# Early sums in two tables of their own, streamed later into a fifth part of each row

### What is the reference?

```python
# first layer: sum the edges' rows at both ends, a small MLP, residual, norm
agg = zeros(N, 64).at[src].add(edge_attr)
agg = agg.at[dst].add(edge_attr)
h = relu(concat([x, agg]) @ W1 + b1)
x = layernorm(x + h @ W2 + b2)
# second layer: a message per edge from the row of its destination
q, k, v = per_head(x, Wq), per_head(x, Wk), per_head(x, Wv)
alpha = (q[dst] * k[dst]).sum(-1) / sqrt(16) * (w2 * w)
out = segment_sum(alpha * v[dst], src, N)
x = layernorm(x + out)
```

### Which lines change?

Two contiguous tables `early[0]` and `early[1]` of one 64-float row per node are added. The first 4 steps (SHARED) scatter both lists into `early[0]`, the second list after the first has landed, while `early[1]` is being zeroed; steps 4 to 31 scatter by source into `early[0]` and by destination into `early[1]`; later steps scatter into the rows of `table`, which have five parts now: centred row, `x + b2`, early sums, sums by source, sums by destination. Parts 3 and 4 are zeroed in 24 pieces during steps 8 to 31. The rows are made from step 48 (FROM) on, two batches a step, each with two loads of early sums more; VectorE adds the early sums with a reduction over a pair. `acc` is zeroed from step 32 on, in 22 pieces. The second stage adds three parts instead of two. Some buffers (`attr`, `left`, `payd`, `zeros`) now lie inside `held`, and `x_in`, `x_b` inside `node_rows`. W1 is loaded in its own order in one transfer, as the parts of a row changed places.

```diff
@@ -32,6 +32,9 @@
 BEHIND = 4
 AHEAD = 2
 EPS = 1e-5
+SHARED = 4
+EARLY = 32
+FROM = 48
 
 
 def build(nc, x, src, dst, edge_attr, edge_w, edge_w2, W1, b1, W2, b2, Wq, Wk, Wv, out):
...
@@ -57,17 +60,21 @@
     assert SB % 4 == 1 and BEHIND == 4 and HELD % 16 == 0
 
 
-    ROW = 4 * F
+
+    ROW = 5 * F
     RP = 792
     NT = P * RP
     assert NT >= N + SPARE and (NT - N) % 32 == 0 and RP % 4 == 0
-    ZW = 9 * F
+    ZW = 18 * F
+    ZEROED = EARLY - 2 * SHARED
     PIECES = SB // 4 - 2
-    assert RP * F % (4 * ZW) == 0 and RP * F // (4 * ZW) == PIECES
+    assert RP * F % (4 * ZW) == 0 and RP * F // (2 * ZW) == PIECES and RP % ZEROED == 0
+    assert 2 * (SB - FROM) == SB + 1 and SHARED == 4 and EARLY % 4 == 0 and FROM % 4 == 0
     BLOCKS = G * (G + 1) // 2
 
     table = nc.dram_tensor("table", (NT, ROW), F32).ap()
     sums = table.rearrange("n (s f) -> (n s) f", f=F)
+    early = [nc.dram_tensor(f"early_{c}", (NT, F), F32).ap() for c in "sd"]
     acc = nc.dram_tensor("acc", (NT, F), F32).ap()
     x1 = nc.dram_tensor("x1", (N, F), F32).ap()
     same_kept = nc.dram_tensor("same_kept", ((SB + 1) * P, BLOCKS * P), BF16).ap()
...
@@ -101,8 +108,8 @@
 
     def x_place(k):
         if is_tail(k):
-            return table[P * COLS:N, :].rearrange("(p j) w -> p j w", p=REST)[:, :, 2 * F:4 * F]
-        return table[0:P * COLS, :].rearrange("(p j) w -> p j w", p=P)[:, bass.ds(k * J, J), 2 * F:4 * F]
+            return table[P * COLS:N, :].rearrange("(p j) w -> p j w", p=REST)[:, :, 0:3 * F]
+        return table[0:P * COLS, :].rearrange("(p j) w -> p j w", p=P)[:, bass.ds(k * J, J), 0:3 * F]
 
     def last_size(f):
         if isinstance(f, int) and f >= CH:
...
@@ -255,7 +266,8 @@
             eng.wait_ge(chain[0]["scatter"], 16 * (TL + 1))
             eng.wait_ge(chain[1]["scatter"], 16 * (TL + 1))
             for s in range(2):
-                eng.wait_ge(x_stored[s], 16 * ((SB - s) // 2 + 1))
+                eng.wait_ge(x_stored[s], 16 * (SB - FROM))
+            eng.wait_ge(S["acc_zeroed"], 16 * PIECES)
 
 
         def quads_before(k):
...
@@ -289,19 +301,23 @@
         @block.sync
         def _(sp):
 
-            def clear_sums(quarter):
-                place = table.rearrange("(p r) w -> p r w", p=P)[:, quarter * RP // 4:(quarter + 1) * RP // 4, 0:2 * F]
-                sp.dma_start(place, zeros[:, 0:2 * F].unsqueeze(1).to_broadcast([P, RP // 4, 2 * F])).then_inc(
+            def clear_early(c, first, runs):
+                place = early[c].rearrange("n f -> (n f)").rearrange("(p r w) -> p r w", p=P, w=ZW)
+                sp.dma_start(place[:, first:first + runs, :],
+                             zeros[:, :].unsqueeze(1).to_broadcast([P, runs, ZW])).then_inc(
+                                 S["early_d_zeroed" if c else "early_s_zeroed"], 16)
+
+            def clear_sums(piece):
+                n = RP // ZEROED
+                place = table.rearrange("(p r) w -> p r w", p=P)[:, bass.ds(piece * n, n), 3 * F:5 * F]
+                sp.dma_start(place, zeros[:, 0:2 * F].unsqueeze(1).to_broadcast([P, n, 2 * F])).then_inc(
                     S["sums_zeroed"], 16)
 
             def clear_acc(piece):
                 place = acc.rearrange("n f -> (n f)").rearrange("(p r w) -> p r w", p=P, w=ZW)
-                sp.dma_start(place[:, bass.ds(piece * 4, 4), :],
-                             zeros[:, :].unsqueeze(1).to_broadcast([P, 4, ZW])).then_inc(S["acc_zeroed"], 16)
-
-            sp.wait_ge(S["zero_made"], 1)
-            clear_sums(0)
-            clear_sums(1)
+                sp.dma_start(place[:, bass.ds(piece * 2, 2), :],
+                             zeros[:, :].unsqueeze(1).to_broadcast([P, 2, ZW])).then_inc(S["acc_zeroed"], 16)
+
             for of, a in ((idx_i[0], src), (idx_i[1], dst), (ew, edge_w), (ew2, edge_w2)):
                 for n, lo, hi in ((P, 0, T), (P, T, TL), (TAIL, TL, TL + 1)):
                     sp.dma_start(of[0:n, lo:hi], a[P * lo:P * lo + n * (hi - lo)].rearrange(
...
@@ -320,19 +336,25 @@
                 else:
                     sp.dma_start(attr[s][:, :], attr_main[:, bass.ds(k * G * F, G * F)]).then_inc(attr_in[s], 16)
 
-            def load_x(i, off):
-                k, s = at(i, off)
-                if not exists(k):
-                    return
+            def load_x(i, off, h):
+
+                n = at(i, off)[0] - FROM
+                if isinstance(n, int) and not 0 <= n <= SB - FROM - 1:
+                    return
+                k = 2 * n + h
                 reuse(sp, S["x_made"], k - 1)
-                sp.dma_start(x_in[s][0:rows(k), :], nodes_of(x, k)).then_inc(x_loaded[s], 16)
-
-            def store_x(i, off):
-                k, s = at(i, off)
-                if not exists(k):
-                    return
+                sp.dma_start(x_in[h][0:rows(k), 0, :], nodes_of(x, k)).then_inc(x_loaded[h], 16)
+                reuse(sp, S["early_added"], k - 1)
+                for c in (0, 1):
+                    sp.dma_start(early_in[h][0:rows(k), c, :], nodes_of(early[c], k)).then_inc(x_loaded[h], 16)
+
+            def store_x(i, off, h):
+                n = at(i, off)[0] - FROM
+                if isinstance(n, int) and not 0 <= n <= SB - FROM - 1:
+                    return
+                k = 2 * n + h
                 sp.wait_ge(S["x_dev"], k + 1)
-                sp.dma_start(x_place(k), v3(x_b[s][0:rows(k), :], 2 * F)).then_inc(x_stored[s], 16)
+                sp.dma_start(x_place(k), v3(x_b[h][0:rows(k), :], 3 * F)).then_inc(x_stored[h], 16)
 
             def store_same(i, off):
                 k, s = at(i, off)
...
@@ -345,28 +367,51 @@
 
             load_attr(0, 0)
             load_attr(0, 1)
-            clear_sums(2)
-            clear_sums(3)
-            load_x(0, 0)
-            sp.dma_start(table[N:NT, :].rearrange("(p r) w -> p r w", p=32)[:, :, 2 * F:4 * F],
-                         zeros[0:32, 0:2 * F].unsqueeze(1).to_broadcast([32, (NT - N) // 32, 2 * F])).then_inc(S["spare_zeroed"], 16)
-            sp.wait_ge(S["sums_zeroed"], 16 * 4)
-
-            def sums_step(i, off):
+            sp.wait_ge(S["zero_made"], 1)
+            runs = RP * F // ZW
+            clear_early(0, 0, runs)
+
+            def sums_step(i, off, stream=False):
                 load_attr(i, off + 2)
-                load_x(i, off + 1)
-                store_x(i, off - 2)
+                if stream:
+                    for h in (0, 1):
+                        store_x(i, off - 1, h)
+                    for h in (0, 1):
+                        load_x(i, off + 1, h)
                 store_same(i, off - 1)
 
-            for n in range(4):
+            for n in range(SHARED):
                 sums_step(0, n)
-            with sp.Fori(1, PIECES) as i:
-                clear_acc(i - 1)
+                clear_early(1, n * runs // SHARED, runs // SHARED)
+                if n > 0:
+                    sp.wait_ge(chain[1]["scatter"], 16 * G * n)
+            sp.dma_start(table[N:NT, :].rearrange("(p r) w -> p r w", p=32)[:, :, 0:3 * F],
+                         zeros[0:32, 0:3 * F].unsqueeze(1).to_broadcast([32, (NT - N) // 32, 3 * F])).then_inc(
+                S["spare_zeroed"], 16)
+            with sp.Fori(1, 2) as i:
                 for n in range(4):
                     sums_step(i, n)
-            clear_acc(PIECES - 1)
-            for k in range(4 * PIECES, SB + 3):
-                sums_step(0, k)
+            with sp.Fori(2, EARLY // 4) as i:
+                for n in range(4):
+                    sums_step(i, n)
+                    sp.wait_ge(chain[1]["scatter"], 16 * G * (4 * i + n - 1))
+                    clear_sums(4 * i + n - 2 * SHARED)
+            with sp.Fori(EARLY // 4, FROM // 4 - 1) as i:
+                clear_acc(2 * i - EARLY // 2)
+                clear_acc(2 * i - EARLY // 2 + 1)
+                for n in range(4):
+                    sums_step(i, n)
+            done = 2 * (FROM // 4 - 1) - EARLY // 2
+            for k in range(FROM - 4, FROM + 4):
+                sums_step(0, k, stream=True)
+            with sp.Fori(FROM // 4 + 1, SB // 4 - 1) as i:
+                clear_acc(i - (FROM // 4 + 1) + done)
+                for n in range(4):
+                    sums_step(i, n, stream=True)
+            for n in range(done + SB // 4 - 1 - (FROM // 4 + 1), PIECES):
+                clear_acc(n)
+            for k in range(SB // 4 * 4 - 4, SB + 2):
+                sums_step(0, k, stream=True)
 
             all_sums_landed(sp)
 
...
@@ -458,21 +503,32 @@
                         dest[:, :], bass.IndirectOffsetOnAxis(ap=target[c][off % 4][:, g:g + 1], axis=0),
                         pay[c][off % 4][:, g * F:(g + 1) * F], None, compute_op=ALU.add).then_inc(sm["scatter"], 16)
 
-            def sums_step(i, off):
+            def shared_step(n):
+                reuse(pool, chain[1]["scatter"], 16 * G * n)
+                scatter(0, early[0], 0, 0, n)
```

(174 more changed lines are left out.)

### What does the profiler show before the change?

One profiled execution on the slowest core, in us unless ns is written; L12 is line 12 of the kernel. 1 busy time (PEld: TensorE's weight loads), 2 busy tenths in 40 slices (PEclk: granted clock), 3 DMA queues, 4 the chain that ended last, 5 costly groups with the idle time before them and its releaser, 6 DMA issues. The chain is left out here.

```text
span 3194.6 us, 49652 instructions
## 1 busy us (share of the span) xinstructions
PE 1568.0 (49%) x14858; PEld 1255.2 (39%) x14858; DVE 1693.2 (53%) x5071; ACT 932.3 (29%) x2650; POOL 2403.8 (75%) x1623
## 2 busy tenths in 40 slices
PE   0033333333333333333307787888878887878200
PEld 0033333333333333333305565566656665556100
DVE  0155555455545554555415666666666666666765
ACT  0022112111211121121103444444444444444322
POOL 0058888888888888888887888888888888887644
PEclk9655555555555555555557989888888888899655
DMA  9986556656566556656635556666666666666699
GB/s 280 282 223 149 113 110 127 123 110 125 113 122 125 110 113 130 118 110 116 113 44 163 154 154 156 159 160 169 172 173 174 171 170 172 172 170 164 208 354 330
DMA packets 505501, 511.28 MB, mean 160 GB/s; under 512 B 190243, under 2 KB 406451, under 8 KB 492967
## 3 DMA queue, kind: packets, MB, share of 16 engines
q1 hardware_dynamic: 309576, 395.40, 38.1%
q0 software_dynamic: 187680, 89.74, 25.4%
q10 hardware_dynamic: 8210, 25.75, 2.0%
HBM read 267.74 MB, written 242.99 MB: 160 GB/s over the span
## 5 line engine op out<-in xcount | busy, mean ns | idle before, releaser
L457 POOL DMA_INDIRECT table<-pays,targets x391 | 635.5, 1625 | 305.8 <-DMA table<-zeros 186.9
L457 POOL DMA_INDIRECT acc<-pays,targets x391 | 649.4, 1661 | 137.0 <-issue 127.5
L457 POOL DMA_INDIRECT table<-payd,targetd x391 | 607.9, 1555 | 119.2 <-issue 102.1
L482 POOL DMA_INDIRECT edge_rows<-table,gidx x391 | 402.2, 1029 | 126.3 <-issue 107.0
L735 PE MATMUL pair<-ident,cols 128*128 128x128 f32 x391 | 108.9, 434 | 592.3 <-ACT cols L544 592.3
L798 PE MATMUL pair<-xaT,w 128*128 128x512 f32 x588 | 368.1, 713 | 0.7 <-ACT xaT L596 0.7
L744 PE MATMUL pair<-parts,samed 128*128 128x64 bf16 x2928 | 169.3, 238 | 398.1 <-DVE samed L931 398.0
L808 PE MATMUL pair<-w2c,hT 128*128 128x64 f32 x2350 | 338.4, 294 | 1.9 <-ACT hT L604 1.8
L808 PEld LDWEIGHTS pair<-w2c,hT 128*128 128x128 f32 x2350 | 332.0, 218 | 3.8 <-ACT hT L604 2.7
L744 PEld LDWEIGHTS pair<-parts,samed 128*128 128x128 bf16 x2928 | 154.1, 128 | 412.9 <-DVE samed L931 412.9
L735 PEld LDWEIGHTS pair<-ident,cols 128*128 128x128 f32 x391 | 70.0, 218 | 607.3 <-ACT cols L544 488.2
(11 more groups left out here) (109 smaller groups left out, 2997.8 us busy)
## 6 DMA issues: line engine op xcount, KB each, us to landing
node_rows<-table SPq DMA_DIRECT2D x97, 1024.0 KB, 5.3
table<-zeros SPq DMA_DIRECT2D x4, 12672.0 KB, 69.0
table<-node_out SPq DMA_DIRECT2D x97, 512.0 KB
same_kept<-sames SPq DMA_DIRECT2D x97, 320.0 KB, 4.4
sames<-same_kept SPq DMA_DIRECT2D x97, 320.0 KB, 5.7
acc<-zeros SPq DMA_DIRECT2D x22, 1152.0 KB
node_out<-in_x SPq DMA_DIRECT2D x97, 256.0 KB
node_rows<-acc SPq DMA_DIRECT2D x36, 512.0 KB, 5.2
```

The lines of the kernel that those rows point to most:

```text
L457: nc.gpsimd.indirect_dma_start(dest[:, :], bass.IndirectOffsetOnAxis(ap=target[c][off % 4][:, g:g + 1], axis=0), pay[c][off % 4][:, g * F: ...
L482: nc.gpsimd.indirect_dma_start(xg[off % 4][0:n, g * ROW:(g + 1) * ROW], None, table[:, :], bass.IndirectOffsetOnAxis(ap=gidx[off % 4][0:n, ...
```

### What were the times without the change?

| what | value |
|---|---|
| median of 3 runs | 3200.16 us (3188.36 to 3205.89) |
| the profiled execution | 3196.71 us, span 3194.6 us |
| busy: GpSimd, VectorE, TensorE, ScalarE | 75%, 53%, 49%, 29% |
| DMA moved | 511.28 MB, mean 160 GB/s |
| `table<-zeros` | 4 transfers of 12672.0 KB, 69.0 us to landing |
| `node_out<-in_x`, one a step | 97 of 256.0 KB |
| `table<-node_out`, one a step | 97 of 512.0 KB |
| `acc<-zeros` | 22 of 1152.0 KB |
| `node_rows<-table`, one a step of the second stage | 97 of 1024.0 KB, 5.3 us to landing |

### Faster or slower?

The kernel now needs 2.5% less time.

The changed kernel took 3117.82 us (median of 4 runs, 3105.88 to 3125.83) against 3199.8 us: a ratio of 0.9745, with a 95% interval of 0.9703 to 0.9787. It is 82 us faster, where 55 us slower was forecast. The profiled execution has a span of 3116.8 us.

What follows compares the result with a forecast made beforehand. The prediction took GpSimd to bound the kernel where the change acts, busy for 84% of a 15.1 us step. Its terms, -90 + 50 + 10 + 60 + 10 + 15 = +55 us on 3200, gave 3255 us, range 3150 to 3350.

Steps and rivals of the forecast that it cites:

- The first scatter starts 90 us earlier: Start of the sums stage: only one contiguous 25.9 MB table must be zeroed first, half as much; -90 us.
- Eight waits in the first four steps, 50 us: First four steps: both lists add into one table in turn, each awaiting the other's landing, about 6 us each; +50 us.
- Zeroing under steps 8 to 31, about free, perhaps 10 us: Steps 8 to 31: zeroing 51.9 MB of the table brings DMA work to 13.4 of 15.1 us a step; +10 us.
- From step 48 on the DMA work exceeds GpSimd's step, 60 us; the end of the stage 10 us more: Two batches a step make it 16.3 us, 50 times 1.2 = 60 us; last clearings of acc and final stores add 10 us.
- 16 us of DMA work against a step of 15.1 us: From step 48 on: streamed transfers take 9.8 us against 2.6, raising a step's DMA work above GpSimd's pace.
- 345 GB/s for large reads: Steps from 48 on: read rate assumed, with about 290 for writes, giving 9.8 us of streamed transfers a step.
- a wait for landing to every step: Steps from 48 on: the next batch's rows wait for the last store to land; within the 16.3 us a step.
- the way to the other side: Rival: streamed transfers overlap fully, shared steps wait only 3 us each, most of 90 us stays; about 3150 us; faster 0.33.
- The second stage costs 15 us more: Second stage: each row is a quarter longer and VectorE adds twice, while GpSimd sets the pace; +15 us.

### Why was the prediction wrong?

**The main cause of the outcome.** Before, GpSimd stood 186.9 us until all 51.9 MB of zeros were in the table. Now it stands 70.4 us, until 25.9 MB in one contiguous table are. GpSimd sets the pace from its first scatter on, so most of this arrives at the end: the first scatter comes 116.6 us earlier, and the span is 77.8 us shorter. Of the 116.6 us, half the bytes at the old 281 GB/s account for about 92, and the rest is rate: in the first 80 us, runs of 4.6 KB went at 388 GB/s, runs of 512 bytes at 281. With both tables zeroed ahead of the scatters, the start moved 61.9 us later; the first four steps took 40.6 us less, and the kernel took 3131.46 us against 3117.82. The earlier start outweighs the waits that it costs, and sharing one table for four steps earns 14 us.

**"The first scatter starts 90 us earlier": right in kind, too small.** It was 116.6 us. The prediction took the zeroing rate of short runs for long ones.

**"Eight waits in the first four steps, 50 us": right in kind, somewhat large.** The four steps took 40.7 us more.

**"Zeroing under steps 8 to 31, about free, perhaps 10 us": right that it is about free.** Steps 4 to 47 did not grow; they took 657.2 us against 667.4. The kernel before with nothing changed but one add of VectorE's made a reduction took 656.3 us for them, so the zeroing itself cost about 1 us net, and the 10 us are those of VectorE's adds, below, which the changed kernel doesn't make in these steps.

**"From step 48 on the DMA work exceeds GpSimd's step, 60 us; the end of the stage 10 us more": wrong, and the step that failed.** The steps from 48 on took 746.1 us against 752.7 before. Set against the kernel before with its scatters freed of VectorE's adds (739.3 us for the same steps), two batches a step in place of one cost 7 us, not 70 (2 to 7 us: in two other runs with the same first stage these steps took 741.4 and 744.4 us). And from the last scatter to the first gather it took 4.0 us, as before, so the final stores and clearings added nothing. Two things went wrong. The sum put 16 us of DMA work against a step of 15.1 us; measured, the share was 1.01 of a step of 15.0 us, so it just fitted. (Its 345 GB/s for large reads came from the last stage, which writes as well.) And the sum charged a wait for landing to every step, but VectorE could wait 93.8 us for stores without GpSimd waiting for a payload, since payloads for up to three steps are kept ahead. That the margin was thin was right: leaving 1.0 MB of loads a step out gave 3113.98 us, no change, though VectorE's wait fell to 17.9 us, and 1.0 MB more a step gave 3219.58 us. The forecast read a busy share near one as time lost, where it was time filled. It had named the way to the other side, transfers that overlap fully, and put it at 3150 us; that half of it came true, and the larger gain at the start and the adds took the time below it.

**A term nobody counted: the adds.** In the kernel before, scatters of the first list, by source, took 1625 ns on average against 1555 for the second. They were held up by VectorE's add of x and b2, which has two inputs in SBUF. With that add made a reduction, and nothing else changed, the kernel before took 3174.07 us, 22 us less, although the reduction is longer (1.2 against 0.69 us). The changed kernel has the reduction, and with adds put back, two a batch, it took 3134.37 us, 17 us more. This paid for the zeroing and the streaming under the scatters.

**"The second stage costs 15 us more": the number was right (14.5), in part by luck.** In four other executions with the same second stage it took 1316.9 to 1325.3 us against 1310.9 before, so the cost is 6 to 14.5 us. Leaving one of VectorE's two adds out brought the kernel to 3075.48 us and that stage from 1325.4 to 1287.2 us, so with the wide rows the extra add costs some 38 us. It works through a wait that the forecast had not counted: each step's first scatter waits until those of the step before have landed. That took 5.05 us from the end of the last of them with the add, 4.33 without it and 3.26 us in the kernel before, and GpSimd waited 46.2 us for it with the add and 9.0 without. Why an add of VectorE's makes landings later stays open. The net was 14.5 because something gave time back: scatters into `acc` took 1605 ns on average against 1661, 22 us over 391 of them. The medians are alike, 1560 and 1565 ns, so it lies in a few long scatters. The time above 1554 ns sums to 43 us before and 21 us in the changed kernel, and before, 42 us of it lay in scatters that overlapped additions or products of VectorE's. So it looks like the adds above, falling less often within a scatter; that was not tested in this stage. It is neither the reduction nor the number of adds: with the reduction alone they took 1662 ns, and without the extra add 1597.

In sum: -117 + 41 - 10 - 7 + 15 = -78 us between the two spans, where the forecast had -90 + 50 + 10 + 70 + 15 = +55.

### What carries over to other kernels?

Where an engine waits idle for a buffer to be cleared and then sets the pace to the end, ask how few bytes, in how long runs, must be cleared before its first instruction; what is taken from that wait arrives at the end for the most part. Transfers moved under such an engine cost little until the engines that feed it can't keep their lead: add the work of a step against the step, and charge only what exceeds it, not every wait of an engine that runs ahead. And where GpSimd issues adding scatters back to back, look at what VectorE does with two inputs in SBUF meanwhile: a longer instruction with one input can be the cheaper one. Look also at how long its scatters take to land, and what other work hides that.

### What did the runs show of the hardware?

- Zeros from SBUF to DRAM went at 281 GB/s in runs of 512 bytes, one every 1024 bytes, and at 388 GB/s in runs of 4.6 KB into a contiguous table, at DMA shares of 0.99 and 0.97. Run length and gaps were not told apart.
- An indirect scatter of 128 rows took 1554 ns on GpSimd in the median, and up to 2042 ns in the first stage of the kernel before, where VectorE adds two operands in SBUF. The page "SBUF — State Buffer" of the Trainium skill, section "Who interferes with whom", states that "A DVE instruction with two SBUF inputs contends with a GpSimd instruction that reads SBUF" and that a reduction does not contend. The runs agree: 1625 to 1563 ns when one add was made a reduction, 1560 to 1592 and 1558 to 1606 ns when adds came back. The same section infers that such an add leaves the generation of descriptors alone. Read as leaving an indirect DMA's instruction alone, that differs from these runs, where GpSimd's instruction took longer beside the add, and the measurement decides; which part of the instruction was held up is not shown.
- A DMA share of 1.01 at 268 GB/s was not yet the limit. With 1.0 MB a step more, 290 GB/s went through at 1.04, and only then did steps grow. So here a share near one did not by itself mean that no more would go through.
- In the second stage, with wide rows, 1.1 us of VectorE's work a step cost 0.39 us a step (38 us in 98 steps), though VectorE was busy for only 68% of it (547.6 of 800 us). With it, a step's adding scatters landed 5.05 us after the end of the last instruction, without it 4.33 us.
